# First expert layer of one-column slots: one 256-column product for both row halves, the sum taken apart

### What is the reference?

```python
E, FF, TOPK, D = 8, 1024, 2, 256
gates, idx = jax.lax.top_k(probs, TOPK)
hid = relu(einsum('nd,edf->nef', h_flat, exp_w1) + exp_b1)
eout = einsum('nef,efd->ned', hid, exp_w2) + exp_b2
y = einsum('ned,ne->nd', eout, combine)     # combine is zero except for a token's two experts
x = x + y
```

### Which lines change?

In a single's layer 1, the high weights now meet both halves of the rows, high and low, in one matmul of 256 columns (a 128-column half of the bank block for each), and the low weights meet the high half in one of 128 columns. ScalarE moves the second half with the bias to SBUF (no relu), VectorE adds the first half to it in `add_halves`, and only that hands back the bank; the relu is taken by the instructions that make the hidden values' high and low halves. Apart from that, the turning of slot 1 stands in the middle of slot 0's layer 1, and its split on ScalarE and VectorE is moved ahead in step 0.

```diff
 relus(k, m, bank):
+                    bias = b1_cur[:, par, blk:blk + 1]
+                    if width(k) == 1:
+                        last = act.activation(relu[:, bank, i, P:ST], banks[bank][:, ST * i + P:ST * i + ST],
+                                              ACT.Identity, bias=bias)
+                    else:
+                        last = act.activation(relu[:, bank, i, :], banks[bank][:, ST * i:ST * i + ST],
+                                              ACT.Relu, bias=bias)
+                last.then_inc(part_ok if width(k) == 1 else relu_ok, 1)
 high(k, m, bank):
-                               ACT.Copy).then_inc(hid_hi, 1)
+                               ACT.Relu if width(k) == 1 else ACT.Copy).then_inc(hid_hi, 1)
 step(k, m) on ScalarE:
                 high(k, m, 0)
+                if k == 0:
+                    split_h(1, None)
                 relus(k, m, 2)
                 high(k, m, 1)
                 relus(k, m, 3)
-                if not last_slot:
+                if k > 0 and not last_slot:
                     split_h(k + 1, m)
 layer1(j, m) on TensorE:
                 for blk in range(FB):
                     bank = blk // 2
+                    if j == 0 and blk == FB // 2:
+                        turn(1, None)
                     if blk % 2 == 0 and j >= 1:
                         pe.wait_ge(relu_ok, BANKS * s + bank - 3)
                     n = 0
-                    for k in range(KD):
+                    if width(j) == 1:
+                        both = banks[bank][:, ST * (blk % 2):ST * (blk % 2) + ST].rearrange("p (h n) -> p h n", h=2)
+                        for k in range(KD):
+                            at = (k * FB + blk) * P
+                            pe.matmul(both, w_split[:, 0, par, 0, at:at + P], slot_h[:, par, :, k, 0:P],
+                                      start=(k == 0), stop=False)
+                            last = pe.matmul(both[:, 0, :], w_split[:, 0, par, 1, at:at + P], slot_h[:, par, 0, k, 0:P],
+                                             start=False, stop=(k == KD - 1))
+                    for k in range(KD if width(j) == TB else 0):
                         for w, h in PARTS:
             turn(0, None)
             layer1(0, None)
-            turn(1, None)
 VectorE:
+            def add_halves(k, m, bank):
+                dve.wait_ge(part_ok, BANKS * single(k, m) + bank + 1)
+                dve.tensor_tensor(relu[:, bank, :, 0:P], banks[bank].rearrange("p (i n) -> p i n", i=2)[:, :, 0:P],
+                                  relu[:, bank, :, P:ST], ALU.add).then_inc(relu_ok, 1)
+
             def low_hid(k, m, bank):
+                if width(k) == 1:
+                    dve.scalar_tensor_tensor(out=hid[:, par, 1, 2 * bank:2 * bank + 2, 0:n], in0=relu[:, bank, :, 0:n],
+                                             scalar=0.0, in1=hid[:, par, 0, 2 * bank:2 * bank + 2, 0:n].bitcast(F32),
+                                             op0=ALU.max, op1=ALU.subtract).then_inc(hid_lo, 1)
+                    return
 dve_step(k, m):
-                low_hid(k, m, 0)
-                low_hid(k, m, 1)
-                low_h(k + 1, m)
-                low_hid(k, m, 2)
-                low_hid(k, m, 3)
+                if width(k) == 1:
+                    add_halves(k, m, 0)
+                    add_halves(k, m, 1)
+                    low_hid(k, m, 0)
+                    add_halves(k, m, 2)
+                    low_hid(k, m, 1)
+                    add_halves(k, m, 3)
+                    low_h(k + 1, m)
+                    low_hid(k, m, 2)
+                    low_hid(k, m, 3)
+                else:
+                    low_hid(k, m, 0)
+                    if k == 0:
+                        low_h(1, None)
+                    low_hid(k, m, 1)
+                    if k > 0:
+                        low_h(k + 1, m)
+                    low_hid(k, m, 2)
+                    low_hid(k, m, 3)
```

More of the change, by code:

```diff
@@ L317, in moe_then_stencil @@
         pool_go = sem("pool_go")
+        part_ok = sem("part_ok")
         tr_done, y_ok = sem("tr_done"), sem("y_ok")
@@ L361, in moved, with single @@
             return 16 * cols_of_parity(k) if m is None else per * m + 16 * cols_of_parity(k) - per
+        def single(k, m):
+            return k // 3 if m is None else TURNS // 3 * m + k // 3 - TURNS // 3
         def column(k, m):
@@ L569, in relus @@
                     blk = 2 * bank + i
-                    last = act.activation(relu[:, bank, i, 0:n], banks[bank][:, ST * i:ST * i + n],
-                                          ACT.Relu, bias=b1_cur[:, par, blk:blk + 1])
-                last.then_inc(relu_ok, 1)
+                    bias = b1_cur[:, par, blk:blk + 1]
[6 more added lines that the diff above has]
+                last.then_inc(part_ok if width(k) == 1 else relu_ok, 1)
             def high(k, m, bank):
```

### Where does the old version spend its time?

How to read it: one execution, slowest core, us unless ns; L and a number is a source line. 1 busy time by engine, 2 the same in 40 slices (tenths; PEclk the granted TensorE clock), 3 DMA queues, 4 the chain that set the end, 5 groups by cost and what they waited for, 6 DMA issues and landing times.

```text
span 390.0 us, 7285 instructions
## 1 busy us (share of the span) xinstructions
PE 329.6 (85%) x2424; PEld 298.2 (76%) x2424; DVE 279.4 (72%) x495; ACT 256.2 (66%) x467; POOL 134.3 (34%) x108
## 2 busy tenths in 40 slices
PE   1676233889999999999999999999999994299995
PEld 1565232889999999999999999999999994143331
DVE  4696772657668678768776866876876780799992
ACT  2578132577797789679769788977976851468211
POOL 1245304032425545552542454554254113011000
PEclk9998655789999999999999999999999998599999
DMA  8903352972667775874866777586587201987411
GB/s 282 323 27 104 86 208 61 337 245 70 233 226 245 269 258 179 275 219 166 284 229 206 243 269 255 189 278 198 174 284 231 77 5 61 304 201 161 108 54 55
DMA packets 49925, 74.85 MB, mean 192 GB/s; under 512 B 3309, under 2 KB 40559, under 8 KB 49776
## 3 DMA queue, kind: packets, MB, share of 16 engines
q1 hardware_dynamic: 45056, 62.13, 47.6%
q0 software_dynamic: 4512, 12.07, 11.0%
q10 hardware_dynamic: 336, 0.39, 0.3%
HBM read 63.56 MB, written 9.31 MB: 187 GB/s over the span
## 4 chain that ended last, share of the span: by engine, by line
PE 76%; DVE 10%; DMA 5%; ACT 4%; issue 3%; POOL 1%; SPq 0%; DVEq 0%; POOLq 0%; ACTq 0%
PE psum L866 32%; PE psum L888 29%; PE psum L915 8%; PE psum L845 2%; DMA raw_b<-in_L_cond_exp_w_dram 2%; DMA t_y<-y_rows 1%; PE psum L832 1%; PE psum L797 1%; DMA x_sb<-in_x_dram 1%; ACT relu L570 1%; POOL rs L697 1%; ACT h_pre L492 1%; DMA gathered<-h_rows,src_cur 1%; DVE st L984 1%; DVE t_b0f L1307 1%
## 5 line engine op out<-in xcount | busy, mean ns | idle before, releaser
L866 PE MATMUL psum<-slot_h,w_split 128*128 128x256 f32 (+1 forms) x1104 | 136.4, 284 | 4.4 <-DVE slot_h L1166 4.4
L866 PEld LDWEIGHTS psum<-slot_h,w_split 128*128 128x128 f32 x1104 | 134.5, 196 | 5.0 <-issue 5.0
L888 PE MATMUL psum<-w_split,hid 128*128 128x256 f32 x936 | 117.8, 285 | 0.2 <-issue 0.2
L888 PEld LDWEIGHTS psum<-w_split,hid 128*128 128x128 f32 x936 | 113.6, 192 | 0.4 <-issue 0.4
L714 POOL DMA_INDIRECT gathered<-h_rows,src_cur x40 | 58.9, 1474 | 144.0 <-DVE src_cur L1149 119.2
L570 ACT ACTIVATE relu<-psum,b_cur 128x256 f32<-128x256 f32 (+1 forms) x184 | 70.3, 446 | 19.6 <-PE psum L866 15.0
L1160 DVE TENSOR_TENSOR w_split<-raw_b,w_split 128x2048 fp32r<-128x2048 f32 x23 | 52.7, 2293 | 22.4 <-ACT w_split L552 22.4
L1154 DVE TENSOR_TENSOR w_split<-raw_a,w_split 128x2048 fp32r<-128x2048 f32 x23 | 52.6, 2288 | 19.0 <-ACT w_split L545 11.9
L1173 DVE TENSOR_TENSOR hid<-relu,hid 128x512 fp32r<-128x512 f32 (+1 forms) x92 | 53.0, 605 | 16.0 <-ACT hid L579 15.3
L727 POOL DMA_INDIRECT y_rows<-y_sb,dst_cur x39 | 53.6, 1375 | 29.2 <-DVE y_sb L1192 13.1
L545 ACT ACTIVATE w_split<-raw_a 128x2048 fp32r<-128x2048 f32 x23 | 44.2, 1922 | 27.4 <-DMA raw_a<-in_L_cond_exp_w_dram 27.3
(11 more groups left out here) (160 smaller groups left out, 271.3 us busy)
## 6 DMA issues: line engine op xcount, KB each, us to landing
raw_a<-in_L_cond_exp_w_dram SPq DMA_DIRECT2D x23, 1024.0 KB, 7.9
raw_b<-in_L_cond_exp_w_dram SPq DMA_DIRECT2D x23, 1024.0 KB, 5.7
t_y<-y_rows SPq DMA_DIRECT2D x6, 512.0 KB, 8.5
x_sb<-t_y POOLq DMA_DIRECT2D x5, 512.0 KB, 4.6
x_sb<-in_x_dram SPq DMA_DIRECT2D x4, 512.0 KB, 7.2
h_rows<-h_tok SPq DMA_DIRECT2D x16, 128.0 KB, 2.2
out_dram<-t_out SPq DMA_DIRECT2D x3, 512.0 KB, 3.0
b_all<-in_L_cond_exp_b_dram SPq DMA_DIRECT2D x1, 1024.0 KB, 10.1
```

Of the source, the lines that this page charges most:

```text
L866: last = pe.matmul(banks[bank][:, ST * (blk % 2):ST * (blk % 2) + rows], w_split[:, 0, par, w, at:at + P], slot_h[:, par, h, k, 0:rows], s ...
L888: last = pe.matmul(banks[bank][:, D * t:D * t + D], hid[:, par, h, blk, P * t:P * t + P], w_split[:, 1, par, w, D * blk:D * blk + D], star ...
```

### How long did it take before?

| | before |
|---|---|
| median of 3 runs | 390.77 us (389.97 to 391.19) |
| profiled execution | 391.81 us |
| its span | 390.0 us |
| TensorE matmul busy | 329.6 us (85%), 2424 matmuls |
| VectorE busy | 279.4 us (72%) |
| ScalarE busy | 256.2 us (66%) |
| DMA | 74.85 MB, mean 192 GB/s |
| TensorE in the stretch 100 to 300 us | 200 of 200 us, granted clock 1.00 |

### Faster or slower?

New time over old: 0.9765, so faster.

| | before | after |
|---|---|---|
| median | 390.37 us (389.69 to 391.19, 4 runs) | 381.39 us (380.44 to 382.18, 4 runs) |
| ratio to before | | 0.9765, 95% interval 0.9736 to 0.9793 |
| profiled execution, its span | 391.81, 390.0 us | 380.79, 378.9 us |

What follows compares the result with a forecast made beforehand. The prediction took TensorE to bound the kernel where the change acts, by number of matmuls more than columns. From 390.8 us, less 11.8 for singles, plus 1.5 for waits, less 1.5 at the start, it forecast 379.0 us, between 376.2 and 383.5.

Steps and rivals of the forecast that it cites:

- The main cause: Singles' first layer: 16 matmuls of 256 and 16 of 128 columns replace 48 of 128, saving 1.7 us each, 11.8 in all.
- The start: Slot 1's first layer: its 2.44 us wait for the rows' low half ends about 1.7 us sooner, counted as 1.5.
- The given-back part: Over all slots and at their end: 1.5 us of the saving lost to waits from later hand-overs.
- its conclusion for these rows: Pair behind a single: rows' low half at about 199.3 us, wanted at about 200.6, so in time, about 1 us left.
- The sum: Whole kernel: 390.8 - 11.8 + 1.5 - 1.5 = 379.0 us.

### Why was the prediction nearly right, and where it was not?

**The main cause, predicted and shown.** The kernel is 9.0 us faster mainly because the first layer of a single, a slot of one 128-row column, takes 32 matmuls instead of 48, on an engine that was full: between 100 and 300 us of the kernel before, TensorE was busy for 200 of 200 us. The prediction priced this layer by the count, at 0.114 us for a matmul of 128 columns and 0.124 for one of 256, and expected 1.7 us per single, 11.8 in all. Read from start to start, the layer took 5.31 us before and 3.66 after: 1.65 us each, 11.6 in all. The number of columns was the same, 6144. A kernel with the same 32 matmuls but a third more columns took 3.84 us per single, so up to 256 columns it is the count that is paid for. Two further kernels both had slot 1 turned earlier and the first-layer weights loaded ahead, and TensorE stood full in both; the one with the changed singles was 12.1 us faster than the one with the old.

Every matmul here loads weights of its own, so no run tells the price of the matmul from that of its load. From start to start a matmul took 5.31 / 48 = 0.111 us with 128 columns and 5.76 / 48 = 0.120 us with 256. The Trainium skill, page "TensorE: Matmul & The Clock Gate", section "LDWEIGHTS (loading the stationary operand)", puts a weight load at its columns divided by 1.2, in ns; for the 128 columns of these weights that is 107 ns, an estimate by the page's formula. The traces' 111 and 120 ns lie just above it.

**The start: right mechanism, half the size.** The prediction counted 1.5 us for turning slot 1's rows earlier, a part of the 2.44 us that TensorE had waited for them. With the earlier turning alone the kernel took 387.08 us, ratio 0.9921, 3.1 us less. There the wait fell from 2.44 to 0.46 us and slot 1's layer 1 behind it from 7.48 to 5.98 us, as the clock no longer fell. The prediction's own row showed 7.48 us for 48 matmuls that take 5.92 elsewhere, and it passed over this. In the changed kernel's trace the start, from slot 0's first product to the first single, took 20.87 us for 23.79, which is 2.9 less. There the whole wait is gone, and the 48 matmuls behind it are no longer slow. But slot 0's own layer ran at the low clock for longer, 5.24 us for its first 24 matmuls where a full clock takes 2.88, so that the layers 1 of slots 0 and 1 together took 14.49 us for 14.78. So most of the 2.9 us in this one trace is the wait. How long the low clock lasts at slot 0 differs from trace to trace (4.60 us for the first 24 matmuls with the earlier turning alone).

**The given-back part: the step that failed.** The prediction gave back 1.5 us "for such waits over all slots, and for the end of the slots". In the profiled execution of the changed kernel it was 4.9 us:

| | us |
|---|---|
| wait for a pair's rows at 173.4, and a short one at 162.3 | 1.80 + 0.14 |
| lower clock behind the first of them (7.50 for 5.92) | 1.58 |
| wait before the last layer 1, and a slightly slower layer behind it | 1.04 + 0.09 |
| the last layer 2, 0.42 for 0.18 | 0.24 |

Two things were missed. The first is the clock again. The second is that lateness adds up. In the first pair behind a single, ScalarE makes the high half of the next slot's first-layer weights, and its relus and the next rows stand behind that. In the changed kernel it began on them after TensorE had begun the pair's layer, and in nearly every period of three slots by more than in the one before, until TensorE waited:

| TensorE began the pair's layer at | 100.80 | 131.47 | 162.27 | 196.57 | 227.25 | 257.92 | 288.60 |
|---|---|---|---|---|---|---|---|
| ScalarE began on the weights at | 101.77 | 132.71 | 166.08 | 196.66 | 227.99 | 259.46 | 291.56 |
| later by, us | 0.97 | 1.24 | 3.81 | 0.09 | 0.74 | 1.54 | 2.96 |

Behind the 3.81 came the wait of 1.80 us, which put ScalarE level again, and behind the 2.96 that of 1.04. In the kernel before, ScalarE began on them between 2.15 us ahead of TensorE and 0.31 us behind it, with no trend. The prediction looked at one period and moved it by one saving. It also put the time at which TensorE wants the rows of the pair behind the single at 202.2 us in the kernel before, where the trace has 201.71; its conclusion for these rows held nearly all the same, as the only wait for them was the 0.14 us at 162.3.

The loop is this. The first-layer weights of a slot are loaded behind the second-layer weights of the slot before, and those must wait until VectorE has freed their buffer, at the end of its step two slots earlier: a late step makes a late load, and this a late step. Before, TensorE took 32.33 us per three slots (157.85 to 190.18), and the loop kept up; at 30.67 us (100.80 to 131.47) it fell behind. With the first-layer weights queued ahead of the second-layer ones, all work the same, the waits behind slot 1 were gone and the kernel took 375.1 us, ratio 0.961 to before. Without VectorE's additions (one product left out) it took 376.9; there ScalarE was late by 0.64, 0.74 and 2.73 us, TensorE waited once, 0.82 us, and then the lateness stayed between 0.67 and 1.53. So the new waits come from the two together, and either cure takes nearly all of them. Why one step of the lateness is so much larger than the others, with the additions (1.24 to 3.81) and without them (0.74 to 2.73), is not shown.

The sum came within 2.4 us partly by luck, because two errors ran against each other: the start brought 1.4 us more than predicted, and the waits took 3.4 us more. By the traces, from slot 0's first product to the end of the last layer 2, it is 2.9 + 11.6 - 4.9 = 9.6 us, and the span of that stretch went from 256.5 to 247.2, 9.3 us. The medians differ by 9.0. The profiled spans differ by 11.1: 2.5 of it lie behind the last layer 2, and the changed kernel's slot 0 began 0.7 us later. The stretch behind the last layer 2 was between 61.6 and 64.2 us long over the kernels here and follows no change.

What stays open: how much the waits cost in an unprofiled run. Between the changed kernel and the one with queued weights it is 0.0155 x 390.4 = 6.1 us, over the 4.9 of the one trace. The intervals allow both.

### What carries over to other kernels?

Where every product loads its own weights, count the matmuls and not the columns, as far as 256 columns, the widest that was measured here, and put operands that share a weight side by side in one matmul. Before taking time from the fullest engine, look at whether the next one still waits for it: here ScalarE waited 15.0 us for TensorE before and under 1 us after, and once that reserve was spent, the order in which buffers are refilled decided what of the saving was left. With the loads reordered it waited 18.3 us for TensorE again. Price a wait of TensorE of nearly 2 us or more with the slower layer behind it (1.6 us here), and follow a loop of loads over several periods rather than one.

### What did the runs show of the hardware?

Waits of TensorE ahead of a layer fell into two sorts. After 0.82 us (without the additions) and 1.04 us (changed kernel) the layer behind took 6.01 us, 0.09 over the usual 5.92. After 1.80 us (changed kernel), 1.88 us (changed singles with slot 1 turned as before) and 2.44 us (before) it took 7.50, 7.50 and 7.48 us, so that about 1.6 us came on top of the wait. The mean granted clock of that layer was 0.77 in the changed kernel (173.4 to 180.7 us) and in the one before (79.8 to 87.3 us). In the changed kernel the granted clock was still 1.00 during the wait (171.6 to 173.4 us), 0.50 from 175 to 177, and 1.00 again from 178. The Trainium skill, page "TensorE: Matmul & The Clock Gate", section "What's actually happening", describes a clock gate with two levels, 2.4 and 1.2 GHz, that follows how busy TensorE has been. The traces agree: after the long idle time before slot 0 the granted clock was 0.50 (66 to 70 us of the kernel before), in full stretches 1.00, and behind a wait of 1.8 us amid such a stretch part of the next layer ran at the lower one.
